# Streaming each tile's expert weights through four buffers and turning the up-projection round, in a fused transformer layer

**Profiler page.** One profiled execution on the slowest core, in us unless ns is written; L12 is line 12 of the kernel. 1 busy time (PEld: TensorE's weight loads), 2 busy tenths in 40 slices (PEclk: granted clock), 3 DMA queues, 4 the chain that ended last, 5 costly groups with the idle time before them and its releaser, 6 DMA issues.

```text
span 304.3 us, 4502 instructions
## 1 busy us (share of the span) xinstructions
PE 230.5 (76%) x1436; PEld 125.7 (41%) x1436; DVE 161.5 (53%) x461; ACT 106.2 (35%) x215; POOL 102.6 (34%) x107
## 2 busy tenths in 40 slices
PE   0073280875889979898998987999459999999980
PEld 0052130431544144343443336467425666656550
DVE  6956999389476024768878079270021333333330
ACT  1000060240474436455667852325002222223320
POOL 9800060199192007400000000027512565556651
PEclk9997586595695558779999998799957999999997
DMA  6500005695665674195005960002231111121000
GB/s 194 189 0 0 1 26 94 113 152 94 110 152 116 97 121 91 31 146 92 0 6 174 400 259 2 0 8 89 79 78 26 52 50 40 40 47 47 26 9 0
DMA packets 21637, 24.74 MB, mean 81 GB/s; under 512 B 3778, under 2 KB 17672, under 8 KB 21616
## 3 DMA queue, kind: packets, MB, share of 16 engines
q1 hardware_dynamic: 20016, 22.10, 31.4%
q0 software_dynamic: 1600, 2.38, 2.9%
HBM read 11.71 MB, written 4.08 MB: 52 GB/s over the span
## 4 chain that ended last, share of the span: by engine, by line
PE 54%; DVE 20%; DMA 7%; issue 5%; SPq 5%; another core or an unknown queue 4%; ACT 3%; POOL 1%; POOLq 0%; DVEq 0%
PE bank L1070 13%; PE bank L937 7%; PE bank L919 6%; PE bank L1088 6%; PE bank L893 6%; PE bank L875 4%; DVE smax L670 4%; DMA stacks<-stacks 3%; PE bank L1078 3%; DMA stacks<-parts 2%; SPq L299 2%; SPq L308 2%; PE bank L1016 2%; PE bank L834 2%
## 5 line engine op out<-in xcount | busy, mean ns | idle before, releaser
L670 DVE TENSOR_REDUCE smax<-bank 128x2 f32<-128x384 f32 x96 | 50.1, 554 | 36.5 <-PE bank L893 35.5
L477 ACT ACTIVATE p_ring<-bank 128x384 f32<-128x384 f32 x96 | 45.4, 491 | 50.6 <-PE bank L919 49.7
L893 PE MATMUL bank<-stacks 96*128 96x192 bf16 (+1 forms) x256 | 38.4, 294 | 12.1 <-DMA stacks<-stacks 5.5
L1070 PE MATMUL bank<-stacks,p_ring 128*128 x76 | 43.6, 660 | 2.1 <-DVE p_ring L794 1.8
L412 POOL DMA_INDIRECT xs_scratch<-hn,slot_u x12 | 11.8, 982 | 81.7 <-issue 81.7
L919 PE MATMUL bank<-stacks 99*128 99x192 bf16 (+1 forms) x256 | 35.8, 277 | 2.3 <-ACT p_ring L477 2.2
L801 DVE TENSOR_TENSOR stacks<-bank,stacks 128x512 f32<-128x512 f32 x19 | 13.1, 691 | 45.1 <-PE bank L1070 45.1
L387 POOL TENSOR_TENSOR r<-f_ring,parts 128x384 f32<-128x384 f32 x14 | 12.8, 917 | 70.3 <-ACT f_ring L462 69.6
L541 ACT ACTIVATE stacks<-bank 128x512 f32<-128x512 f32 x19 | 11.3, 597 | 61.3 <-PE bank L1070 61.3
L893 PEld LDWEIGHTS bank<-stacks 96*128 96x128 bf16 (+1 forms) x256 | 15.9, 115 | 40.7 <-DVE smax L670 19.8
L937 PE MATMUL bank<-p_ring,vaug 128*32 128x384 f32 (+1 forms) x256 | 30.9, 573 | 0.3 <-ACT oT L484 0.3
(11 more groups left out here) (127 smaller groups left out, 296.2 us busy)
## 6 DMA issues: line engine op xcount, KB each, us to landing
stacks<-parts SPq DMA_DIRECT2D x48, 96.0 KB, 3.7
stacks<-in_w_dram SPq DMA_DIRECT2D x8, 512.0 KB, 7.7
stacks<-stacks SPq DMA_DIRECT2D x16, 192.0 KB, 3.1
stacks<-in_w_dram SPq DMA_DIRECT2D x8, 256.0 KB, 8.4
stacks<-stacks SPq DMA_DIRECT2D x16, 96.0 KB, 3.5
xs_scratch<-empty SPq DMA_DIRECT2D x19, 64.5 KB, 3.1
p_ring<-xs_scratch SPq DMA_DIRECT2D x19, 64.5 KB
wp_sb<-in_wpack_dram SPq DMA_DIRECT2D x1, 900.0 KB, 9.0
```

Of the source, the lines that this page charges most:

```text
L477: act.activation(p_ring[:, half % 2, g % GH, :, :], bank[2 + g % 2][:, 0:2 * SEQ].rearrange("p (s q) -> p s q", s=2), ACT.Exp).then_inc(ex ...
L670: dve.tensor_reduce(smax[:, p % 2, j, 2 * hd:2 * hd + 2], bank[g % 2][:, 0:2 * SEQ].rearrange("p (s k) -> p s k", s=2), AX.X, ALU.max, neg ...
L893: ins = pe.matmul(bank[g % 2][r0:r0 + rn, SEQ * s:SEQ * (s + 1)], q_st[p % NST][0:SROWS, 2 * hd + s, 128 * j + r0:128 * j + r0 + rn], k_st ...
L1070: pe.matmul(bank[UP_BANKS[m][t % 2]][:, :], xsT[:, t % 2, :], w13_sb[:, bass.ds(e, 1), m, :].rearrange("p a i -> p (a i)"), start=True, st ...
```

**Starting point.**

| what | value |
|---|---|
| time, median of 3 runs | 305.18 us (301.49 to 306.32) |
| time of the profiled execution | 306.36 us |
| its span | 304.3 us |
| mean granted clock of TensorE | 0.847 |
| busy: PE, DVE, ACT, POOL | 230.5, 161.5, 106.2, 102.6 us |
| HBM read, written | 11.71 MB, 4.08 MB |

**Task.**

```python
logits = xf @ gate_w.T                        # xf: 1536 tokens x 128
wts, idx = top_k(logits, 1)                   # softmax over one value: weight 1
h = silu(xf @ w1[e].T) * (xf @ w3[e].T)       # e = idx of the token, 512 hidden
y = h @ w2[e].T
y = y + gelu(xf @ sw1.T) @ sw2.T              # shared expert
out = residual + y
```

**Patch.**

- Instead of all experts at once, SP loads one expert's weights per tile, into one of four buffers (`NW`); its registers hold the expert number. A tile's load waits until down of the tile four earlier is done. The loads of tiles 0 and 1 are issued as soon as `et_done` is there, the others after the third store of the base.
- In `up`, the weights become the stationary operand, in four blocks of 128, and the turned rows the moving one. The hidden values come out already turned, so `turn_g` and `copy_gT` and the bank and buffer between them go; `gate` writes what `down` reads.
- PE reads no expert number any more; SP reads it (from `et_i`) ahead of each pair of loads. `turn_x` goes two tiles ahead, between the two halves of `up`, with three `xsT` buffers; `take_x` goes ahead of `gate` on DVE.
- `xs` has a buffer per tile, loaded in three DMAs of 2, 5 and 12 tiles; the row numbers are copied per group.
- Residual rows are gathered five tiles ahead instead of two, `y_base` has a buffer per tile (and its clearing covers 19 x 128 values instead of 3 x 128), `y_sb` four.

The diff, without the declarations of semaphores and banks:

```diff
@@ -80,9 +80,10 @@
         free_q = words[:, 4 * SF:5 * SF]
         free_k = words[:, 5 * SF:6 * SF]
 
-        assert E * (2 * I + IC * D) <= 4 * SF
-        w13_sb = words[:, 2 * SF:2 * SF + E * 2 * I].rearrange("p (e m i) -> p e m i", e=E, m=2)
-        w2_sb = words[:, 2 * SF + E * 2 * I:2 * SF + E * (2 * I + IC * D)].rearrange("p (e c d) -> p e c d", e=E, c=IC)
+        NW = 4
+        assert NW * (2 * I + IC * D) <= 2 * SF
+        w13_sb = words[:, 2 * SF:2 * SF + NW * 2 * I].rearrange("p (b m i) -> p b m i", b=NW, m=2)
+        w2_sb = words[:, 2 * SF + NW * 2 * I:2 * SF + NW * (2 * I + IC * D)].rearrange("p (b c d) -> p b c d", b=NW, c=IC)
...
@@ -179,21 +180,26 @@
         a_sh = carve("stack", 2, IC, 512)
-        NX = 3
-        xs = carve("exp", NX, XW)
-        xsT = carve("exp", 2, D)
+        X_GROUPS = ((0, 2), (2, 7), (7, SLOT_TILES))
+        xs = words[:, 4 * SF:4 * SF + SLOT_TILES * XW].rearrange("p (t x) -> p t x", t=SLOT_TILES)
+
+        def x_group(t):
+            return next(i for i, (a, b) in enumerate(X_GROUPS) if a <= t < b)
+
+        NXT = 3
+        xsT = carve("exp", NXT, D)
         sA = carve("stack", 2, I)
-        gate_sb = carve("stack", 2, I)
         gT = carve("exp", 2, I)
-        NY = 3
+        NY = 4
         y_sb = carve("exp", NY, D)
-        y_base = carve("exp", NY, D)
+        y_base = carve("exp", SLOT_TILES, D)
+        AHEAD = 5
         id_u = sb("id_u", [128, SLOT_TILES], U32)
...
...
@@ -336,28 +343,32 @@
                     if p + 1 < PAIRS:
                         copy_blocks(p + 1, ch)
             sp.wait_ge(st_ready, TJ * HEADS * (PAIRS - 1))
-            for e in range(E):
-                sp.dma_start(w13_sb[:, e, :, :], w13[e, :, :, :]).then_inc(ld_exp, 16)
-                sp.dma_start(w2_sb[:, e, :, :], w2[e, :, :, :]).then_inc(ld_exp, 16)
-
-
-            def load_xs(t):
-                if t >= NX:
-                    sp.wait_ge(x_tr, t - NX + 1)
-                    sp.wait_ge(id_done, t - NX + 1)
-                sp.dma_start(xs[:, t % NX, :], xs_dram[128 * t:128 * (t + 1), :]).then_inc(xs_ld[t % NX], 16)
+
+            def load_expert(t):
+                if t >= NW:
+                    sp.wait_ge(y_mm, t - NW + 1)
+                e = sp.value_load(et_i[0:1, t:t + 1], min_val=0, max_val=E - 1)
+                sp.dma_start(w13_sb[:, t % NW, :, :], w13[bass.ds(e, 1), :, :, :].rearrange("a p m i -> p (a m) i")).then_inc(w_ld[t % NW], 16)
+                sp.dma_start(w2_sb[:, t % NW, :, :], w2[bass.ds(e, 1), :, :, :].rearrange("a p c d -> p (a c) d")).then_inc(w_ld[t % NW], 16)
+
+            def load_xs(i):
+                a, b = X_GROUPS[i]
+                sp.dma_start(xs[:, a:b, :], xs_dram[128 * a:128 * b, :].rearrange("(t p) x -> p t x", p=128)).then_inc(xs_ld[i], 16)
 
             base_v = base_dram.rearrange("(t p) d -> p t d", p=128)
+            sp.wait_ge(et_done, 1)
+            for t in range(2):
+                load_expert(t)
             for tc in range(2):
                 sp.wait_ge(sh_add, tc + 1)
                 sp.dma_start(base_v[:, 4 * tc:4 * tc + 4, :], h[:, 4 * tc:4 * tc + 4, :]).then_inc(base_st, 16)
             sp.wait_ge(scattered, 16 * T)
-            for t in range(NX):
-                load_xs(t)
+            for i in range(len(X_GROUPS)):
+                load_xs(i)
             sp.wait_ge(sh_add, 3)
             sp.dma_start(base_v[:, 8:12, :], h[:, 8:12, :]).then_inc(base_st, 16)
-            for t in range(NX, SLOT_TILES):
-                load_xs(t)
+            for t in range(2, SLOT_TILES):
+                load_expert(t)
 
 
         @block.gpsimd
...
@@ -416,23 +427,23 @@
                 return bass.IndirectOffsetOnAxis(ap=id_u[:, t:t + 1], axis=0)
 
             def gather_base(t):
-                pool.wait_ge(id_done, t + 1)
+                pool.wait_ge(id_done, x_group(t) + 1)
                 if t == 0:
                     pool.wait_ge(base_st, 16 * 3)
                     pool.wait_ge(base_clear, 1)
-                if t >= NY:
-                    pool.wait_ge(y_cp, t - NY + 1)
-                pool.indirect_dma_start(out=y_base[:, t % NY, :], out_offset=None, in_=base_dram, in_offset=index(t),
-                                        bounds_check=B * SEQ - 1, oob_is_err=False).then_inc(based[t % NY], 16)
-
-            gather_base(0)
-            gather_base(1)
+                if t >= NB:
+                    pool.wait_ge(y_cp, t - NB + 1)
+                pool.indirect_dma_start(out=y_base[:, t, :], out_offset=None, in_=base_dram, in_offset=index(t),
+                                        bounds_check=B * SEQ - 1, oob_is_err=False).then_inc(based[t % NB], 16)
+
+            for t in range(AHEAD):
+                gather_base(t)
             for t in range(SLOT_TILES):
                 pool.wait_ge(y_cp, t + 1)
                 pool.indirect_dma_start(out=out, out_offset=index(t), in_=y_sb[:, t % NY, :], in_offset=None,
                                         bounds_check=B * SEQ - 1, oob_is_err=False).then_inc(stored[t % NY], 16)
-                if t + 2 < SLOT_TILES:
-                    gather_base(t + 2)
+                if t + AHEAD < SLOT_TILES:
+                    gather_base(t + AHEAD)
             for i in range(NY):
                 pool.wait_ge(stored[i], 16 * len(range(i, SLOT_TILES, NY)))
 
...
@@ -540,17 +551,8 @@
                     act.wait_ge(gated, t - 1)
                 act.activation(sA[:, t % 2, :], bank[UP_BANKS[0][t % 2]][:, :], ACT.Silu).then_inc(silu_done, 1)
 
-            def copy_gT(t):
-                act.wait_ge(g_tr, t + 1)
-                if t >= 2:
-                    act.wait_ge(y_mm, t - 1)
-                act.activation(gT[:, t % 2, :], bank[GT_BANK][:, :], ACT.Copy).then_inc(g_cp, 1)
-
             for t in range(SLOT_TILES):
                 silu(t)
-                if t >= 1:
-                    copy_gT(t - 1)
-            copy_gT(SLOT_TILES - 1)
 
 
         @block.vector
...
@@ -786,32 +788,39 @@
 
             def take_x(t):
 
-                dve.wait_ge(xs_ld[t % NX], 16 * (t // NX + 1))
-                dve.tensor_copy(id_u[:, t:t + 1], xs[:, t % NX, D:XW]).then_inc(id_done, 1)
                 dve.wait_ge(x_tr, t + 1)
-                if t >= 2:
-                    dve.wait_ge(up_b, t - 1)
-                dve.tensor_copy(xsT[:, t % 2, :], bank[XT_BANK][:, 0:D]).then_inc(x_cp, 1)
+                if t >= NXT:
+                    dve.wait_ge(up_b, t - NXT + 1)
+                dve.tensor_copy(xsT[:, t % NXT, :], bank[XT_BANK][:, 0:D]).then_inc(x_cp, 1)
 
             def gate(t):
                 dve.wait_ge(up_b, t + 1)
                 dve.wait_ge(silu_done, t + 1)
                 if t >= 2:
-                    dve.wait_ge(g_tr, t - 1)
-                dve.tensor_tensor(gate_sb[:, t % 2, :], bank[UP_BANKS[1][t % 2]][:, :], sA[:, t % 2, :], ALU.mult).then_inc(gated, 1)
+                    dve.wait_ge(y_mm, t - 1)
+                dve.tensor_tensor(gT[:, t % 2, :], bank[UP_BANKS[1][t % 2]][:, :], sA[:, t % 2, :], ALU.mult).then_inc(gated, 1)
 
             def add_base(t):
                 dve.wait_ge(y_mm, t + 1)
-                dve.wait_ge(based[t % NY], 16 * (t // NY + 1))
+                dve.wait_ge(based[t % NB], 16 * (t // NB + 1))
                 if t >= NY:
                     dve.wait_ge(stored[t % NY], 16 * (t // NY))
-                dve.tensor_tensor(y_sb[:, t % NY, :], bank[Y_BANKS[t % 2]][:, 0:D], y_base[:, t % NY, :], ALU.add).then_inc(y_cp, 1)
-
+                dve.tensor_tensor(y_sb[:, t % NY, :], bank[Y_BANKS[t % 2]][:, 0:D], y_base[:, t, :], ALU.add).then_inc(y_cp, 1)
+
+            def take_ids(i):
+                a, b = X_GROUPS[i]
+                dve.wait_ge(xs_ld[i], 16)
+                dve.tensor_copy(id_u[:, a:b], xs[:, a:b, D]).then_inc(id_done, 1)
+
+            take_ids(0)
             take_x(0)
+            take_x(1)
+            take_ids(1)
+            take_ids(2)
             for t in range(SLOT_TILES):
+                if t + 2 < SLOT_TILES:
+                    take_x(t + 2)
                 gate(t)
-                if t + 1 < SLOT_TILES:
-                    take_x(t + 1)
                 if t >= 1:
                     add_base(t - 1)
             add_base(SLOT_TILES - 1)
...
@@ -1054,62 +1063,48 @@
             sh_out(2)
 
             def turn_x(t):
-                pe.wait_ge(xs_ld[t % NX], 16 * (t // NX + 1))
+                pe.wait_ge(xs_ld[x_group(t)], 16)
                 if t >= 1:
                     pe.wait_ge(x_cp, t)
                 else:
                     pe.wait_ge(slot_done, 1)
-                pe.transpose(bank[XT_BANK][:, 0:D], xs[:, t % NX, 0:D], ident).then_inc(x_tr, 1)
-
-            def up(t, e, m):
+                pe.transpose(bank[XT_BANK][:, 0:D], xs[:, t, 0:D], ident).then_inc(x_tr, 1)
+
+            def up(t, m):
                 pe.wait_ge(x_cp, t + 1)
+                if m == 0:
+                    pe.wait_ge(w_ld[t % NW], 16 * 2 * (t // NW + 1))
```

(57 more changed lines are left out.)

**Predicted.** PE was taken to bound the loop over tiles. Gains of 11.2 (step), 0.8 (entry) and 2.1 us (end) make 14.1; 306.36 - 14.1 = 292.3, on the median's footing 291.1, said as 291, range 286 to 299.

**After the run.** New time over old: 0.960, so faster.

The changed kernel took 291.94 us (median of four runs, 288.99 to 301.82) against 304.06 for the kernel before, run with it (four runs, 301.49 to 306.32). The ratio is 0.960, 95% interval 0.946 to 0.973: faster by 4%. The profiled execution took 292.39 us with a span of 290.4, against 306.36 and 304.3.

The account below looks back on a forecast made before the run.

Parts of the forecast that it names:

- The step: Loop over tiles: 25 passes at 0.114 us, 2.86 us per step instead of 3.56, 11.2 us gained over 16 steps.
- the way of one load: Loop: from a buffer's release to its weights landing, taken as 4.9 us, up to 6.0, with 5.7 us available.
- The entry: Ahead of the loop: first up at 223.6, first two tiles 9.2 us, third tile at 232.8, 0.8 us gained.
- The end: Last step, behind the loop: 3.76 us instead of 5.92, 2.1 us gained, the tail behind it unchanged.
- What was to fit beneath the step: Loop: work of DVE, POOL (2.66 us), DMA engines (2.65 to 2.9) and a load's way, to be hidden beneath 2.86 us.
- the transfers take PE's place: Rival, loop: weight transfers or POOL bound the step at 3.2 us, 5.4 us lost, 296.5 us; chance 0.20.
- The lost clock: Rival, loop: PE starves, clock falls to 1.2 GHz, such steps cost 5.9 us; 315 us with eight; chance 0.05.
- The weight loads: Rival, up in the loop: each pass costs its 191 ns weight load, step 4.05 us, time 310; chance 0.03.
- the early request and the five gathers ahead hide nothing that was late: Rival, entry and loop: these hide nothing late, the loop waits elsewhere as long, 303 to 307 us; nothing gained, chance 0.06.

Follow-up runs that it names:

- The six and three buffers: Two runs, the changed kernel with six weight buffers instead of four, 287.33 us, and with three instead of four, 320.64 us.
- the early turn alone: The kernel before with one edit: next rows turned ahead of the second up and copied ahead of the gate product; 298.37 us.
- four early loads: The changed kernel with six weight buffers instead of four and four tiles of weights asked for at the entry instead of two; 289.93 us, 0.949 of before.

**Why the prediction was right, point by point.**

The time (291.0 forecast, 291.94 measured) and the sum (14.1 forecast, 306.36 - 292.39 = 13.97 measured) were right, and so was the mechanism of each term, but two of the three sizes were off in opposite directions, the step by 1.8 us too much and the entry by 1.9 too little. That they cancelled is luck, and so is the agreement to 1 us: the changed kernel's second set of runs had its median at 294.36. Term by term, from the timelines of before and after:

- *The step.* Forecast 2.86, a gain of 11.2 us over 16 steps. Measured 2.97 and 56.97 - 47.59 = 9.4. Two sizes lie in it. The passes are cheaper than I took them: 25 passes in 2.79, 0.112 each, below the 0.114 of L1027 and within the bounds. And the loads were late, which cost 3.0 us; I had taken 4.9 for the way of one load and written 6.0 as the other end, with a step of 3.0. The median is 5.9. Two terms were half a microsecond short each. "1.83 from issue to landing" came from a 64.5 KB load with little else on the DMA engines, and with its 2.3 us of transfer it made 4.1, where the second load of each tile lands 4.6 us after its issue, beside gathers that share the engines. And SP needed 0.8 instead of 0.30 from the release to the first issue: the read itself took the 0.3, but the register instructions behind it stood in no term. The six and three buffers show that the way of a load is the cause.
- *The entry.* Forecast a gain of 0.8 (bounds 0.1 and 1.9); measured 233.59 - 230.86 = 2.7, outside them. The first up was right (223.69 for 223.6). The step that failed is the 9.2 us for the first two tiles, 7.2 in fact. My first price (0.236 per pass) took the lower clock for all 42 passes, the second (0.114 over the mean clock of 0.59) the clock of a stage in which PE had gaps; without gaps it came back sooner, 4.8 us behind the first up instead of 8.2 (4.0 to 5.1 in the profiles of all eleven runs without gaps there), so that 2.3 of the 7.2 us ran at the upper level. That the order of turn and copy does this is shown by the early turn alone, in the old kernel.
- *The end.* Forecast 3.76 for the last step and 2.1 gained, last down's end at 282.3; measured 3.73, 2.2 and 282.18. The tail behind it was to stay; it is 0.36 longer (8.19 against 7.83 us from the last down's end to the end of the span). The three gains measured make 14.3, and this takes them to the 13.97.
- *What was to fit beneath the step.* POOL works without a longer pause than 0.31 us from 228.35 to 261.3, at 2.67 us for a pair (236.28 to 238.95 above; forecast 2.66), and waits for DVE from then on. The first scatter went at 234.95 (234), the weights of tile 2 landed at 229.42 (229.5), the clearing of `y_base` took 2.08 (2.4), all as forecast and none on the path. The weights' loads that left the attention's end were counted as nothing, and the last scatter ended at 218.93 instead of 218.69. The DMA engines never were the bound: with four early loads they serve a 2.79 us step at 0.75.
- *The rivals.* That the transfers take PE's place came true by half, as lateness of single loads and not as a rate. The lost clock didn't come, and the kernel with three buffers shows how near it is. The weight loads don't show: passes are 0.112 us apart, though each has its own weight load (192 ns at the median), and the same columns streamed by 512 cost 0.86 / 8 = 0.107. The rule of the Trainium skill quoted in the prediction ("TensorE: Matmul & The Clock Gate", section "Back-to-back issue gap", 81 ns against 131) would make four small passes cost 2.5 times a large one; for these float32 passes the ratio is 4 x 0.112 / 0.43 = 1.04, and the measurement decides.
- *What was judged wrongly without harm to the sum*: "the early request and the five gathers ahead hide nothing that was late, which I hold for true already". As a change to the kernel before alone neither was tried. But the change makes both necessary: it moves the weights out of the attention's end into the entry and the loop. Without the early request the entry costs 6.5 us more; with two gathers ahead the tail grows by 3.0 us and the stages by 1.0.

So of the 3.56 - 2.79 = 0.77 us per step, 0.27 come from the earlier turn and copy, 0.09 from the loop's other edits (down 0.93 instead of 1.02; whether this is PE's reads of expert numbers that are gone, or the register addresses, wasn't tried apart), and 0.41 from the stationary weights; 0.18 of it is given back by late loads.

**What to carry to other kernels.**

When weights that were resident are streamed, ask not only whether the DMA engines can move the bytes in a step, but how many steps pass between the release of a buffer and its next use: the way of a load (release, address, issue, landing under traffic) must fit in them, and here two buffers more cost SBUF and one late gather at the start. Keep early requests small enough to be through before the next transfer that the chain waits for. And price a stage at a low clock by what the engine will do there after the change, not by the clock that a gappy stage was granted.

**What was not expected of the hardware.**

- A gather of 128 rows lands in 2.16 us with no weight load beside it (the tail of the kernel with two gathers ahead), in 6.02 beside the weights of four tiles, and over the loop of the changed kernel in 2.6 to 5.1, at a median of 4.4:

```profile
p_ring<-base_scratch,id_u POOLq DMA_INDIRECT x17, 4.4
```

- With three buffers, six of eight waits of 2.2 to 2.9 us on PE were followed by a stretch at the lower clock; the waits of up to 1.1 us in the changed kernel's two profiled runs, and of up to 1.3 with the late request, were followed by none, and the clock stayed at the upper level through these loops.
- PE is as good as fully fed by 128-column passes with a weight load each: 48.30 us busy in 48.30, with the weight path busy for 48.10 of them.
